# The same six-layer graph program with a new order of steps on every engine and new PSUM banks

**Profiler page.** The page is one execution under the profiler, slowest core; times in us unless marked ns, Lnnn a source line. Parts: engine busy times, 40 slices in busy tenths (PEclk is TensorE's granted clock), DMA queues, the critical chain, the costliest instruction groups (busy, mean ns, idle before and its releaser), DMA issues.

```text
span 397.3 us, 9020 instructions; the slowest of 8 cores (391.5 to 397.3 us)
## 1 busy us (share of the span) xinstructions
PE 340.8 (86%) x3440; PEld 249.8 (63%) x3440; DVE 288.2 (73%) x938; ACT 247.0 (62%) x529; POOL 249.0 (63%) x277
## 2 busy tenths in 40 slices
PE   0659989999899995977986979999999799987786
PEld 0436666666577663745755768777878676865554
DVE  1657978897788894656975546656687998997964
ACT  2455484755474567597887744525547696987970
POOL 3057655878679899686595705304747779673870
PEclk9988999999999996889996989999999999998989
DMA  7990132400112230549064950010000016085674
GB/s 160 281 311 31 60 121 61 142 38 1 18 62 61 61 70 12 118 120 143 3 119 42 165 116 1 2 28 14 2 0 2 2 28 132 4 122 108 115 145 153
DMA packets 57499, 31.53 MB, mean 79 GB/s; under 512 B 51696, under 2 KB 54000, under 8 KB 57456
## 3 DMA queue, kind: packets, MB, share of 16 engines
q1 hardware_dynamic: 55008, 21.91, 27.4%
q10 hardware_dynamic: 2448, 9.05, 7.4%
HBM read 16.79 MB, written 1.57 MB: 46 GB/s over the span
## 4 chain that ended last, share of the span: by engine, by line
PE 27%; POOL 10%; DVE 7%; ACT 6%; DMA 4%; issue 3%; SPq 1%; ACTq 0%; DVEq 0%; POOLq 0%
PE psum L965 9%; PE psum L967 8%; PE psum L966 8%; DMA eT<-e 4%; POOL e L547 3%; ACT scores L933 2%; DVE scores L766 2%; PE psum L993 2%; POOL rstd L485 1%; POOL x_cur L521 1%; SPq L432 1%; ACT e L822 1%; POOL shift L492 1%; ACT hT_hi L822 1%; POOL val_lo L553 1%
## 5 line engine op out<-in xcount | busy, mean ns | idle before, releaser
L965 PE MATMUL psum<-w_hi,hT_hi 128*128 128x384 f16 x264 | 88.9, 337 | 8.5 <-DVE max_h L766 2.7
L966 PE MATMUL psum<-w_lo,hT_hi 128*128 128x384 f16 x264 | 88.8, 336 | 0.0
L967 PE MATMUL psum<-w_hi,hT_lo 128*128 128x384 f16 x264 | 88.6, 335 | 0.0
L965 PE MATMUL psum<-hT_hi,w_hi 128*128 128x256 f16 x288 | 81.3, 282 | 3.7 <-DVE p_lo L570 1.3
L966 PE MATMUL psum<-hT_lo,w_hi 128*128 128x256 f16 x288 | 81.1, 281 | 0.0
L967 PE MATMUL psum<-hT_hi,w_lo 128*128 128x256 f16 x288 | 80.9, 281 | 0.0
L547 POOL TENSOR_TENSOR e<-scores,e 128x512 f16<-128x512 f32 x48 | 55.5, 1168 | 15.0 <-ACT e L822 14.6
L933 ACT ACTIVATE scores<-scores,max_h 128x128 f32<-128x128 f32 x192 | 59.9, 390 | 1.7 <-DVE abs_h L774 1.5
L541 POOL TENSOR_TENSOR p_lo<-work,p_hi 128x768 f16<-128x768 f32 x24 | 40.7, 1695 | 25.1 <-ACT p_hi L822 24.9
L619 DVE SCALAR_TENSOR_TENSOR work<-psum,row 128x768 f32<-128x768 f32 x36 | 34.3, 953 | 19.3 <-PE psum L967 12.3
L965 PEld LDWEIGHTS psum<-w_hi,hT_hi 128*128 128x128 f16 x264 | 26.6, 101 | 27.8 <-DVE max_h L766 3.2
(11 more groups left out here) (120 smaller groups left out, 873.1 us busy)
## 6 DMA issues: line engine op xcount, KB each, us to landing
stage_w<-weights ACTq DMA_DIRECT2D x13, 576.0 KB, 4.2
stage_w<-weights SPq DMA_DIRECT2D x6, 576.0 KB, 10.2
x_cur<-x SPq DMA_DIRECT2D x4, 384.0 KB, 9.8
out<-work SPq DMA_DIRECT2D x8, 192.0 KB, 2.1
row<-rows SPq DMA_DIRECT2D x1, 960.0 KB, 17.0
eT<-e SPq DMA_TRANSPOSE x48, 3.4
row<-rows SPq DMA_DIRECT2D x1, 576.0 KB, 14.2
row<-rows ACTq DMA_DIRECT2D x1, 576.0 KB, 3.7
```

The costliest lines, as they stand in the source:

```text
L965: nc.tensor.matmul(dst, lhs[0], rhs[0], start=first, stop=False)
L966: nc.tensor.matmul(dst, lhs[0], rhs[1], start=False, stop=False)
L967: return nc.tensor.matmul(dst, lhs[1], rhs[0], start=False, stop=last)
```

**Starting point.**

- time, median of 3 (lowest to highest): 401.55 us (397.76 to 403.04)
- the profiled execution: 399.01 us, span of its slowest core 397.3 us, of all cores 391.5 to 397.3
- busy share: PE 86%, PEld 63%, DVE 73%, ACT 62%, POOL 63%
- mean granted clock of TensorE, core 0: 0.953

**Reference program.**

```python
h = relu(layernorm(x)); x = x + L0(h, adj)   # s = 0, 1: softmax(h h^T)*adj, normed; upper, diagonal, lower parts use Wl, Ws, Wr; layernorm; relu
h = relu(layernorm(x)); x = x + L1(h, adj)   # s = 2: 12-head attention, masked where adj is 0
h = relu(layernorm(x)); x = x + L2(h, adj)   # s = 3, 4: left/right bilinear weights, times adj; h @ W_lin; layernorm; relu
h = relu(layernorm(x)); x = x + L3(h)        # s = 5: 12-head attention without adj, then the output projection Wo
```

**Patch.** Only the lists in SCHEDULE are replaced. Each holds the same steps, in another order, and TensorE steps take other PSUM banks; the functions that emit the instructions, and all shapes and buffers, stay. The orders come from a planner that was given durations from traces. Of the 107 lines replaced, the first ones of each engine and some of the last:

```diff
     "sync": (
-        "ldx.0.0 ldb.0.0 ldt.0.2 lda.0.0 ldw.1.0 lda.0.3 ldx.0.2 lda.0.2 ldw.0.0 ldx.0.1 ldw.2.0 ldr.0.0 ldr.1.0 ldt.0.1 "
-        "ldx.0.3 lda.0.1 ldw.4.0 ldt.0.3 ldw.3.0 ldt.0.0 ldw.5.0 tr01.2.0 tr00.2.0 tr02.2.0 tr11.2.0 tr12.2.0 tr10.2.0 "
...
+        "ldx.0.1 ldb.0.0 ldx.0.0 ldx.0.3 ldw.0.0 ldw.1.0 ldw.2.0 ldr.0.0 lda.0.0 lda.0.1 ldx.0.2 lda.0.2 ldw.3.0 ldw.4.0 "
+        "ldw.5.0 ldt.0.2 ldt.0.1 lda.0.3 ldt.0.0 ldt.0.3 ldr.1.0 tr02.2.0 tr01.2.0 tr11.2.0 tr10.2.0 tr12.2.0 tr00.2.0 "
+        "tr11.2.1 tr10.2.1 tr00.2.1 tr01.2.1 tr12.2.1 tr02.2.1 tr01.2.2 tr02.2.2 tr00.2.2 tr11.2.2 tr10.2.2 tr12.2.2 "
...
     ),
     "tensor": (
-        "T.0.0@01 u.0.0@0 hr.0.0@12 hl.0.0@34 A.0.0@0 T.0.1@56 hs.0.0@34 hl.0.1@56 u.0.1@0 T.0.2@12 hr.0.1@56 cx.0.0@34 "
-        "hs.0.1@56 u.0.2@3 hl.0.2@12 A.0.1@0 T.1.0@45 hr.0.2@67 cx.0.1@12 T.0.3@45 u.1.0@0 hl.1.0@12 hr.1.0@67 hs.0.2@12 "
...
-        "OT0.5.2@4 OT1.5.2@5 wo1.5.2@5 wo0.5.2@4 pv0.5.3@6 pv1.5.3@4 OT0.5.3@6 OT1.5.3@4 wo0.5.3@6 wo1.5.3@4"
+        "T.0.1@01 T.0.0@23 u.0.1@0 u.0.0@2 hl.0.1@34 hl.0.0@56 hr.0.0@34 A.0.0@2 hr.0.1@56 hs.0.0@34 T.0.2@01 A.0.1@7 "
+        "hs.0.1@34 cx.0.0@01 u.0.2@2 hl.0.2@56 cx.0.1@01 hr.0.2@56 T.1.0@01 hs.0.2@34 A.0.2@5 T.0.3@67 hl.1.0@01 T.1.1@67 "
...
+        "wo0.5.1@4 OT1.5.2@5 OT0.5.2@0 pv1.5.3@3 wo0.5.2@0 wo1.5.2@7 OT1.5.3@3 pv0.5.3@5 OT0.5.3@5 wo1.5.3@3 wo0.5.3@5"
     ),
     "scalar": (
-        "ln.0.0 Th.0.0 wh.1.0 wh.0.0 un.0.0 ue.0.0 wh.2.0 ln.0.1 rs.0.0 ln.0.2 Ah.0.0 hlh.0.0 Th.0.1 wh.4.0 hrh.0.0 "
-        "wh.3.0 un.0.1 hlh.0.1 Th.0.2 rs.1.0 ue.0.1 ldw.6.0 wh.5.0 hrh.0.1 zy.0.0 wh.6.0 Ah.0.1 ldw.7.0 un.0.2 gn.1.0 "
...
+        "ln.0.1 ln.0.0 Th.0.1 Th.0.0 wh.0.0 wh.1.0 un.0.0 wh.2.0 un.0.1 rs.0.0 ue.0.0 hlh.0.1 hlh.0.0 ue.0.1 wh.3.0 "
+        "Ah.0.0 hrh.0.0 wh.4.0 ln.0.2 Ah.0.1 Th.0.2 wh.5.0 ldw.6.0 ldw.7.0 hrh.0.1 ln.0.3 wh.6.0 ldw.8.0 un.0.2 ue.0.2 "
...
     ),
     "vector": (
-        "x0.0.0 xa.0.0 sb1.2.3 Tl.0.0 be.0.0 wl.1.0 um.0.0 x0.0.2 sm1.0.0 x0.0.1 sb2.2.3 xa.0.2 xa.0.1 sm2.0.0 wl.0.0 "
-        "as.3.2 sm3.0.0 sb1.2.0 sm4.0.0 sb2.2.0 wl.2.0 sb1.2.2 hlb.0.0 x0.0.3 as.3.1 xa.0.3 Al.0.0 Tl.0.1 hrb.0.0 dg.0.0 "
...
+        "x0.0.1 xa.0.1 x0.0.0 xa.0.0 x0.0.3 Tl.0.1 xa.0.3 be.0.0 Tl.0.0 wl.0.0 um.0.1 um.0.0 wl.1.0 wl.2.0 sb1.2.0 "
+        "hlb.0.1 sm1.0.0 sm2.0.0 hlb.0.0 sb1.2.2 sb2.2.2 sm3.0.0 sm4.0.0 x0.0.2 xa.0.2 sm1.0.1 hrb.0.0 sm2.0.1 wl.3.0 "
...
     ),
     "gpsimd": (
-        "xv.0.0 xp.0.0 xs.0.0 xv.0.1 xv.0.2 xp.0.1 xp.0.2 xs.0.2 xs.0.1 hll.0.0 xv.0.3 am.0.0 hrl.0.0 xp.0.3 hll.0.1 "
...
-        "el10.5.1 vw.5.1 vw.5.2 el00.5.2 el11.5.2 el12.5.2 el10.5.2 el01.5.2 el02.5.2 xb.5.3 xb.5.2 el11.5.3 el12.5.3 "
-        "el01.5.3 el02.5.3 el00.5.3 el10.5.3 vw.5.3"
+        "xv.0.1 xp.0.1 xs.0.1 xv.0.0 xp.0.0 xs.0.0 hll.0.0 xv.0.3 xv.0.2 xp.0.3 xs.0.3 xp.0.2 xs.0.2 hrl.0.0 hll.0.1 "
...
+        "el00.5.1 el01.5.1 el10.5.2 el12.5.2 vw.5.2 el11.5.2 el00.5.2 el01.5.2 el02.5.2 el12.5.3 el11.5.3 vw.5.3 el10.5.3 "
+        "el00.5.3 el02.5.3 el01.5.3 xb.5.3 xb.5.2"
     ),
```

**Estimate beforehand.** TensorE was taken to bound most of the kernel. About 7 us gained at the start, less about 1 given back, nothing from the middle or tail, took 401.5 us to about 395.5, range 388 to 403.

**After the run.** Run time went down by 7.2%.

The kernel takes 372.0 us (370.93 to 372.55), where the old one took 401.25 us in the same comparison (397.76 to 403.04): a ratio of 0.928, 95% interval 0.921 to 0.934. The experiments are compared by the median span of the cores whose granted clock was above 0.94 ("full-clock cores" from here on), since in many of their executions some cores held a lower clock for long: by that measure the old kernel has 393.4, 393.6 and 394.6 us beside the three batches of experiments, and the new one 368.6.

What follows compares the result with a forecast made beforehand.

Steps and rivals of the forecast that it cites:

- the start: First 40 us, TensorE busy for 23.4: new load and step order gains about 7 us, gives back about 1, leaves 6.
- the middle: For instance 200 to 240 us, TensorE busy 32.7 us at clock 0.87: gaps by many small causes, nothing expected on balance.
- a wait of 9.1 us: TensorE's longest early wait for a layernorm transpose, laid to load and ScalarE order; most of it removed, about 7 us.
- gave 1 back for steps whose inputs come later: At the start, adjacencies arrive later and pair 1's transpose stands ahead of pair 0's scores: about 1 us lost.
- the bias rows: At the start, scaled by ScalarE only at 26.5 us, holding every biased projection; new lists issue them eighth instead of twelfth.
- the start's gain passes through to the end: TensorE is nearly full in the next stretch, so the 6 us left over should reach the kernel's end.
- The tail: End of the kernel: said to have a chain similar to the middle's, with no gain counted.
- The strongest other side: Attention layers: early gain kept only up to there, then 10 us more in-order waits, 410 us; slower by over 2%: 0.05.
- the two signs: In the attention layers, new orders meet late DMA transposes and lower clocks, within the slower case of 410 us.

**Why the prediction was wrong.**

The prediction said 395.5 us, 6 us less than before, all of it from the start. The kernel took 372.0 us, 29 less.

**The main cause.** The new lists let TensorE pass through the heads of layer 2 and into layers 3 and 4 in 88 us instead of 105. What TensorE has lost at some point is the time there less the length at full clock of the steps done so far; near the end the new kernel had lost 26.5 us less than the old one, and 17.0 of these come from this stretch, which holds the steps from 106 to 182 us of work. In every kernel that held the new order there, whatever stood around it, the stretch took 87 to 88 us, and in every one that held the old order of all engines there, 104 to 105. With the old order on both sides and the new one only there, the kernel ran in 385.4 us where the old one ran in 394.6 (medians over cores at a granted clock above 0.94, as are all spans below). Of the chain of work and waits that sets the time of this stretch, matmuls were 20% in the old order and are 58% in the new. The idle time of TensorE fell there from 18.8 to 6.5 us: the steps that need the DMA transposes of the softmax waited 1.8 us in all instead of 8.7, and two other waits, of 4.0 and 2.3 us, are gone. Begun at 100 instead of 106 us of work the same stretch gives 14.3 us, as the new order loses 5.3 us at its first scores, where the old loses 1.8.

**The step that failed** is the sentence that the middle "has gaps by many small causes; there I expect nothing on balance": a term of the sum put at nothing, for no other reason than that its causes were small and many. The prediction's own row for 200 to 240 us showed TensorE busy for 32.7 of 40 us at a clock of 0.87, beside 38.2 at 1.00 from 40 us on. Many small waits were taken as something that a new plan could not remove. The trace of the old kernel held a bound that the sum could have used: TensorE took 105 us for steps of 76 us, which left 29 us to be had in that stretch; 17 were got. For one place a cause is seen, ahead of a wait of 2.5 us of TensorE: GpSimd stood for 4.4 us before a residual sum whose input was late, for 3.7 of them with a ready low part of softmax weights behind it.

**The start** came out near the forecast size, but by luck. The prediction took 7 us from a wait of 9.1 us that it read as the wait for the second layernorm, that of pair 1, gave 1 back for steps whose inputs come later, and expected 6 us. The 9.1 us are the first wait of the kernel, from its beginning to the first transpose, and the new order has it too: it is 8.8 us before and 9.0 after (medians over the eight cores). The wait for pair 1 was 2.4 us, and the wait for the second pair is still 2.1. TensorE had lost 6.1 us less by 30 us of work all the same. Behind the first wait its idle time fell from 7.9 to 3.4 us, above all by three other waits: for the low part of the first layernorm's result (1.9 to 0.15 us), for a weight's low part (1.8 to nothing) and for a bank that the step adding the bias had to read (1.3 to nothing). Another 2.2 us is work that ran nearer to full speed; on core 0 the granted clock in the first 40 us went from 0.91 to 1.00. Of what the prediction said, the bias rows fit: they were scaled at 20.6 us instead of 26.5. With the old start put back alone the kernel ran 7.0 us longer, 375.6 us.

**That the start's gain passes through to the end** was right: with the old start and the new rest TensorE stood 4.6 us behind the new kernel at 30 us of work and still 3.8 us at 313.

**The tail** was said to have a similar chain, with nothing to gain, and so it is: from 256 to 313 us of work TensorE lost 15.0 us in the old order and 15.6 in the new.

**The strongest other side**, that the attention layers would meet late DMA transposes and lower clocks and cost 10 us, named the place and the two signs, with the wrong sign of the change.

**The stretch behind it**, from 182 to 256 us of work, gave another 4.3 us (a loss of 1.2 us instead of 5.5), which the prediction did not look at. With the new order up to there and the old one behind, the kernel took 376.2 us, 7.6 more than the new one.

**The clock.** TensorE was busy for 9.5 us less over the whole kernel for the same matmuls, which looks like a third of the gain. As a cause of its own it brings little. With extra matmuls in five of the old kernel's gaps the clock rose from 0.961 to 0.978, and the time fell by 0.7 us over all executions: in the stretch 5.4 us less were lost by running slowly, and 3.6 us more between the steps. What an equal clock would leave of the new kernel's gain was not measured.

**What stays open** is which moves in the lists carry the 17 us. GpSimd's queue alone, with three steps moved, gave 1 to 3 us. The other engines' lists weren't tried one by one. What the banks contribute apart from the order is not separated either.

**What to carry to other kernels.**

Divide a trace by the work of the limiting engine, not by time: for each stretch, its length less the full-speed length of the steps in it is the most that a new order can give there, and here the stretch in which no engine was full and the chain went around through all of them is where the new plan won most. Before a wait is put into a sum, look where it stands in time: the longest wait of the first 45 us was the first of the kernel, which the new order kept. A head of a queue that waits with ready steps behind it can cost time even on an engine that is busy for 63%, as GpSimd was. Cutting two orders together at a point shows what each stretch is worth, but read the loss right behind the join: with the new start ahead of the old rest, the join cost all that the start had brought.

**What the runs showed of the hardware that was not expected.**

The granted clock of TensorE fell from 2.4 to 1.2 GHz at the same three waits of the old kernel on all eight cores (in the heads of layer 2, at about 152, 171 and 209 us, idle gaps of 2.3 to 4.1 us), and filling a gap of 4.0 us with 26 matmuls whose result nobody reads brought it from 0.59 to 1.00 there. With a mean clock higher by 0.017 over the whole kernel the span was still the same within 0.2%: the profile's mean clock is not a measure of what a change of it would bring.
